# Channel norm ahead of a state-space layer: centering without the selector wait, affine step on VectorE, first tokens copied by VectorE and GpSimd

## Chip, cores and metric

The kernel runs on one core of a Trainium2 chip. The metric is the time of one execution in device microseconds; the number for the kernel before is the median of three executions.

## What is computed

The input `x` has shape (2, 32, 64, 64): two images of 32 channels and 4096 pixels. Four layers are applied in turn, each as `x = x + layer(group_norm(x))`, where the group norm has one group per channel:

- layer 0: an affine modulation by bicubically enlarged tables
- layer 1: a 3x3 neighbourhood attention with a small feed-forward part
- layer 2: a Mamba layer (selective state-space scan) over the 4096 pixels of an image
- layer 3: a modulated deformable 3x3 convolution

The change lies in the beginning of layer 2:

```python
xf = jnp.swapaxes(x.reshape(Bsz, d_model, L), 1, 2)
mu = jnp.mean(xf, axis=-1, keepdims=True)
var = jnp.mean(jnp.square(xf - mu), axis=-1, keepdims=True)
xn = (xf - mu) * jax.lax.rsqrt(var + 1e-05) * ln_w + ln_b
...
xz = xn @ W_in.T
xin, z = jnp.split(xz, 2, axis=-1)
xc = jnp.swapaxes(xin, 1, 2)
xc = jax.lax.conv_general_dilated(xc, conv_w[:, None, :], window_strides=(1,), padding=[(d_conv - 1, 0)], feature_group_count=d_inner)
u = jax.nn.silu(jnp.swapaxes(xc + conv_b[None, :, None], 1, 2))
```

So each pixel is normalized over its 32 channels (the channel norm), scaled by `ln_w` and `ln_b`, projected to 64 + 64 channels, and convolved causally with four taps along the pixels.

## The kernel before

All layers run in one launch. An image half (2048 pixels) of 32 channels takes 32 partitions, so `X` (128 x 2048, f32) holds both images. Work goes in four banks of 512 columns (`BANK`), the size of one PSUM bank; `PS` is the whole PSUM, eight banks. Each engine has its program written out by hand, in order, with semaphores between the engines; nothing is planned by a scheduler.

**The channel norm** (`norm_tensor`, `norm_scalar`, `norm_vector`, `norm_sync`). VectorE writes the group-normed `g` in four banks (L697) and signals `g_ready`. TensorE multiplies each bank by a constant matrix that takes off the channel mean (`center`, L647); ScalarE squares the result (`square`, L667); TensorE averages the squares over the 32 channels (`mean`, L654); ScalarE makes `exp(-0.5 * ln(var + eps))` of them (`inverse`, L671 and L673); VectorE multiplies the centered bank by that (L715, signal `normed`); ScalarE applies `ln_w` and `ln_b` and writes the result back into `g` (`affine`, L679, signal `xn_ready`). ScalarE's order is square 0, 1, inverse 0, square 2, inverse 1, affine 0, square 3, affine 1, inverse 2, 3, affine 2, 3. Before the first `center`, TensorE waits for `sel_in`: two loads that the sync queue issued at the layer's start (L631 the selectors of the later scan, 768 KB; L632 a slice of the output weights, 8 KB). VectorE waits for `sel_in` too, ahead of the cast of the selectors to bf16 (L717).

**The tokens.** `XN` (128 x 2 x 4096) holds the tokens four times, in four groups of 32 partitions, group j shifted by 3 - j pixels, so that one matmul does projection and convolution together. For image 0's first half, eight transfers fill it (L613): in two parts of 1024 pixels, four shifts each. The sync queue issues six of them (four for part 0 after two `xn_ready`, two for part 1 after four), ScalarE's queue the other two after its last affine. The other three halves are filled by twelve transfers of 256 KB each from the sync queue (L607), which follow in its order; then come the weights of layer 3.

**The projection** of image 0 (`project_first_tensor` and its partners). TensorE goes through four chunks of 1024 pixels. For chunk c it does two `u` banks (L1047), then for the chunk before `b_and_c` (L1068), then the `z` part (L977) and `delta(c)` (L1060, needs SiLU of both `u` banks). `u` banks 0 and 2 wait for `xn_part`, bank 4 for the transfers of the second half. ScalarE applies SiLU (L1092, L1096), for which a function table has to be loaded; VectorE takes up `delta` (L1125, L1126) and the residues (L1133, L1139). After that follows the scan: `helped_vector` (L1375 and on), with GpSimd making products (L1351).

One f32 matmul of 128 x 512 stands in the profile as two records, so x4 there is two matmuls.

## Time and profile before

| | |
|---|---|
| median of three executions | 970.76 us (969.5 to 970.99) |
| profiled execution, its own time | 967.44 us |
| its span in the trace | 965.6 us |
| mean granted TensorE clock | 0.79 |
| busy: TensorE / VectorE / ScalarE / GpSimd | 751.2 / 827.4 / 377.3 / 578.8 us |

The profile is of one execution. Times in its rows are microseconds from the start of the span unless marked ns. PE is TensorE's matmuls, PEld its weight loads, DVE VectorE, ACT ScalarE, POOL GpSimd, SP the sync queue (SPq, ACTq: what an engine's queue issues). "L647" is line 647 of the kernel. The granted clock is a share of 2.4 GHz. In a timeline a row has start, duration, engine, line, operation, out<-in, count, and in brackets how long the engine had been idle before, and what ended that.

### The profile page before, as it was taken

Reading aid. Unit: us, or ns where it says so; the run is one execution under the profiler, and the core shown is the slowest. Engines: PE = TensorE matmul, PEld = TensorE weight load, DVE = VectorE, ACT = ScalarE, POOL = GpSimd, SP = SyncE. Lnnn points to the kernel's source line nnn. Section 1 sums busy time; section 2 is a strip of 40 time slices with the busy share of each in tenths; the row PEclk is TensorE's granted clock in tenths of the full one; section 3 lists DMA queues with packets and bytes.
Section 4 is the critical chain, followed back from the end, with each engine's and each line's share of the span. In section 5 each row is a group of like instructions: output and inputs, shape, how many; then the busy total and the mean of one; then the engine's idle time right before and its main releaser. Section 6 shows DMA issues by size and latency. Waiting matters only on the chain.

```text
span 965.6 us, 8631 instructions
## 1 busy us (share of the span) xinstructions
PE 751.2 (78%) x2526; PEld 344.1 (36%) x2527; DVE 827.4 (86%) x1200; ACT 377.3 (39%) x530; POOL 578.8 (60%) x536
## 2 busy tenths in 40 slices
PE   3445958577777878589677897859289999999997
PEld 1122423111111225245333453424245544444443
DVE  4889845799899588899998989984999999999796
ACT  1130156655454446211111111101087668776730
POOL 1000200377664177777777777777777777777775
PEclk9765989787789988556666565657578999999899
DMA  5000018000000321121221222226484665554532
GB/s 128 0 0 1 0 37 174 4 0 1 0 1 0 79 65 50 49 53 47 52 52 49 52 52 52 52 73 163 95 199 118 150 149 131 138 132 117 117 75 60
DMA packets 33173, 66.71 MB, mean 69 GB/s; under 512 B 12432, under 2 KB 13712, under 8 KB 32144
## 3 DMA queue, kind: packets, MB, share of 16 engines
q1 hardware_dynamic: 17056, 32.92, 15.1%
q0 software_dynamic: 15360, 31.49, 12.7%
q10 hardware_dynamic: 720, 1.86, 0.9%
q8 instruction: 17, 0.28, 0.1%
q14 instruction: 20, 0.16, 0.0%
HBM read 54.95 MB, written 3.67 MB: 61 GB/s over the span
## 4 chain that ended last, share of the span: by engine, by line
DVE 37%; PE 20%; POOL 16%; issue 9%; ACT 2%; DMA 1%; DVEq 1%; POOLq 0%; SPq 0%; ACTq 0%
POOL got L826 15%; DVE scratch L1297 6%; DVE scratch L1375 5%; PE PS L1717 5%; PE PS L862 3%; DVE scratch L1703 3%; DVE PS L1294 3%; DVE scratch L1382 3%; DVE prodg L837 2%; PE PS L1250 2%; PE PS L1500 2%; PE PS L1235 2%; DVE scratch L1302 2%; DVE prodg L842 1%; DVE XN L1703 1%
## 5 line engine op out<-in xcount | busy, mean ns | idle before, releaser
L826 POOL DMA_INDIRECT got<-corner_table,idx_slot x405 | 395.3, 976 | 123.4 <-issue 119.8
L1235 PE MATMUL PS<-parts,selb 96*128 96x512 bf16 (+1 forms) x256 | 103.7, 521 | 91.4 <-DVE scratch L1297 41.9
L1717 PE MATMUL PS<-scratch,UZ 128*128 128x512 f32 (+1 forms) x288 | 135.6, 621 | 2.9 <-DVE scratch L1703 2.9
L862 PE MATMUL PS<-ln_g,w 128*128 128x32 f32 x576 | 108.7, 358 | 0.0
L862 PEld LDWEIGHTS PS<-ln_g,w 128*128 128x128 f32 x576 | 106.3, 285 | 0.0
L826 POOL DMA_INDIRECT got<-corner_table,idx_all x75 | 77.8, 1037 | 35.2 <-issue 21.7
L1250 PE MATMUL PS<-scratch,wt 128*64 128x512 f32 x256 | 97.6, 853 | 1.2 <-DVE scratch L1382 1.2
L868 ACT ACTIVATE G<-PS 128x32 f32 (+1 forms) x32 | 6.2, 195 | 231.2 <-PE PS L862 231.1
L1235 PEld LDWEIGHTS PS<-parts,selb 96*128 96x128 bf16 x256 | 20.0, 111 | 205.7 <-DVE scratch L1297 59.5
L1695 ACT ACTIVATE scratch<-UZ,knot 128x512 f32<-128x512 f32 (+1 forms) x128 | 81.6, 708 | 0.4
L1351 POOL TENSOR_TENSOR scratch<-scratch 128x1024 f32<-128x1024 f32 x16 | 37.6, 2351 | 71.0 <-DVE scratch L1366 48.5
L1717 PEld LDWEIGHTS PS<-scratch,UZ 128*128 128x128 f32 (+1 forms) x288 | 54.0, 196 | 72.8 <-issue 50.4
L1297 DVE TENSOR_TENSOR_SCAN scratch<-scratch,carry,PS 128x1024 f32<-128x1024 f32 x32 | 75.1, 2347 | 1.1
L1717 PE MATMUL PS<-XN,UZ 128*128 128x512 f32 x144 | 68.3, 625 | 1.9 <-DVE XN L1703 1.9
L1336 ACT ACTIVATE PS<-XN,negA 128x1024 f32<-128x1024 f32 x32 | 35.8, 1118 | 57.2 <-DVE scratch L1375 57.2
L341 POOL TENSOR_TENSOR X<-X,enh 128x512 f32<-128x512 f32 x4 | 5.1, 1279 | 87.9 <-DVE enh L462 87.9
L1275 ACT ACTIVATE scratch<-XN,negA 128x1024 f32 x32 | 35.8, 1144 | 34.7 <-DVE XN L1289 26.1
L1351 POOL TENSOR_TENSOR got<-scratch 128x1024 f32<-128x1024 f32 x16 | 38.7, 2419 | 17.2 <-ACT scratch L1329 17.1
L1703 DVE SCALAR_TENSOR_TENSOR XN<-XN 128x512 f32<-128x512 f32 (+1 forms) x72 | 45.4, 691 | 0.2
L1703 DVE SCALAR_TENSOR_TENSOR scratch<-scratch,XN 128x512 f32<-128x512 f32 (+1 forms) x72 | 45.4, 691 | 0.3
L1703 DVE SCALAR_TENSOR_TENSOR scratch<-scratch,UZ 128x512 f32<-128x512 f32 (+1 forms) x72 | 45.3, 690 | 0.3
L837 DVE TENSOR_TENSOR prodg<-got,PS 128x1152 f32<-128x1152 f32 x32 | 43.1, 1345 | 0.0
(357 smaller groups left out, 1303.1 us busy)
## 6 DMA issues: line engine op xcount, KB each, us to landing
UZ<-dense_rows SPq DMA_DIRECT2D x24, 512.0 KB, 5.7
got<-corner_table,idx_slot POOLq DMA_INDIRECT x405, 2.8
UZ<-dense_rows SPq DMA_DIRECT2D x96, 64.0 KB, 2.3
XN<-ln_g SPq DMA_DIRECT2D x6, 256.0 KB, 5.9
got<-corner_table,idx_all POOLq DMA_INDIRECT x75
X<-in_x SPq DMA_DIRECT2D x4, 256.0 KB, 5.0
corner_table<-scratch SPq DMA_DIRECT2D x2, 512.0 KB, 5.1
UZ<-scratch SPq DMA_DIRECT2D x4, 256.0 KB, 4.2
```

Of the source, the lines that this page charges most:

```text
L826: pool.indirect_dma_start(got[:, slot, tap, :, :].rearrange("p k c -> p (k c)"), None, tables[b], bass.IndirectOffsetOnAxis(ap=index[:, ta ...
L837: tell(v, nc.vector.tensor_tensor(prodg[:, 0:n, :, :].rearrange("p t k c -> p (t k) c"), got[:, slot, 0:n, :, :].rearrange("p t k c -> p ( ...
L862: last = nc.tensor.matmul(group_psum(slot), w3[:, t, :], colgs[slot][:, t * C:t * C + C], start=False, stop=(t == n - 1))
L1235: last = nc.tensor.matmul(PS[:, first + n, :], selb[:, which, j, :], parts[:, bass.ds(i * CHUNK + n * BANK, BANK)], start=True, stop=True)
L1250: last = nc.tensor.matmul(PS[64 * n:64 * n + 64, 4, :], wt[:, W_SUM:W_SUM + DI], dBC[:, j % 2, n * BANK:(n + 1) * BANK], start=False, stop ...
L1275: nc.scalar.activation(dA[:, j % 2, :], dl[:, bass.ds(i * CHUNK, CHUNK)], ACT.Exp, scale=negA[:, j:j + 1]).then_inc(sc["exp_done"], 1)
L1297: tell(v, nc.vector.tensor_tensor_scan(hs, dA[:, j % 2, :], banks(0, 2), carry[:, j:j + 1], ALU.mult, ALU.add), sc["h_done"], s + 3)
L1351: nc.gpsimd.tensor_tensor(dBu[j % 2], dus[c % 2], Bs[j % 2], ALU.mult).then_inc(sc["dbu_done"], 1)
L1375: tell(v, nc.vector.tensor_tensor_scan(hs, banks(6, 2), dBu[j % 2], carry[:, j:j + 1], ALU.mult, ALU.add), sc["h_done"], s + 3)
L1695: nc.scalar.activation(ramps[k][rows, j, :], loads[k][rows, 1, :], ACT.Relu, bias=knot[rows, j:j + 1]).then_inc(de["ramps"], 1)
L1703: nc.vector.scalar_tensor_tensor(ramps[k][rows, j, :], ramps[k][rows, j, :], 1.0, hats[k][rows, :], ALU.min, ALU.mult).then_inc(de["prods" ...
L1717: last = nc.tensor.matmul(PS[:, n % 4, :], steps[rows, j, :, :].rearrange("p b c -> p (b c)"), ramps[k][rows, j, :], start=(j == 0), stop= ...
```

## The change

TensorE no longer waits for `sel_in` before it centers. The affine step moves from ScalarE to VectorE, right behind the product of the same bank, as a `tensor_scalar` from `sq` to `g`. The eight token transfers of image 0's first half are replaced by sixteen copies of 32 x 512: per bank, VectorE copies shifts 2 and 3 behind its affine, GpSimd shifts 0 and 1 after `xn_ready` (new function `norm_gpsimd`, ahead of its work for the scan). TensorE's `u` banks 0 to 3 wait for both copies of their own bank, and for `z_bank(0)` for the last Exp; the waits for `rstd_done` and `normed` ahead of the projection go. The sync queue waits for all four `xn_ready` and goes straight to the second half's transfers. ScalarE's SiLU table is asked for by hand ahead of the chunk loop.

```diff
-        xn_part = [sem(f"xn_part{k}") for k in range(2)]
-
-        def load_part(engine, k, shifts):
+        xn_vector, xn_pool = sem("xn_vector"), sem("xn_pool")
+
+        def copy_tokens(ops, n, shifts, signal):
             for j in shifts:
-                engine.dma_start(XN[32 * j:32 * j + 32, 0, k * CHUNK + 3 - j:(k + 1) * CHUNK + 3 - j],
-                                 g[0:32, k * CHUNK:(k + 1) * CHUNK]).then_inc(xn_part[k], 16)
+                ops.tensor_copy(XN[32 * j:32 * j + 32, 0, n * BANK + 3 - j:(n + 1) * BANK + 3 - j],
+                                g[0:32, n * BANK:(n + 1) * BANK]).then_inc(signal, 1)
...
             sp.wait_ge(ln["zeroed"], 1)
-            for k in range(2):
-                sp.wait_ge(ln["xn_ready"], 2 * k + 2)
-                load_part(sp, k, range(4 - 2 * k))
+            sp.wait_ge(ln["xn_ready"], 4)
             sp.wait_ge(ln["sel_in"], 32)
+
+        def norm_gpsimd(pool):
+            pool.wait_ge(ln["zeroed"], 1)
+            for n in range(4):
+                pool.wait_ge(ln["xn_ready"], n + 1)
+                copy_tokens(nc.gpsimd, n, (0, 1), xn_pool)
...
-            pe.wait_ge(ln["sel_in"], 32)
             center(0), center(1), mean(0), center(2), mean(1), center(3), mean(2), mean(3)
...
-            def affine(n):
-                if n == 0:
-                    act.wait_ge(ln["zeroed"], 1)
-                act.wait_ge(ln["normed"], n + 1)
-                nc.scalar.activation(g[:, n * BANK:(n + 1) * BANK], sq_part(n), ACT.Identity, bias=V(V_LNB), scale=V(V_LNW)
-                                     ).then_inc(ln["xn_ready"], 1)
-
-            square(0), square(1), inverse(0), square(2), inverse(1), affine(0), square(3), affine(1), inverse(2), inverse(3)
-            affine(2), affine(3)
-            act.wait_ge(ln["xn_ready"], 4)
-            load_part(act, 1, (2, 3))
+            square(0), square(1), inverse(0), square(2), inverse(1), square(3), inverse(2), inverse(3)
...
             for n in range(4):
                 v.wait_ge(ln["rstd_done"], n + 1)
-                nc.vector.tensor_tensor(sq_part(n), PS[:, n, :], sq_part(n), ALU.mult).then_inc(ln["normed"], 1)
+                tell(v, nc.vector.tensor_tensor(sq_part(n), PS[:, n, :], sq_part(n), ALU.mult), ln["normed"], n + 1)
+                tell(v, nc.vector.tensor_scalar(g[:, n * BANK:(n + 1) * BANK], sq_part(n), V(V_LNW), V(V_LNB), ALU.mult, ALU.add),
+                     ln["xn_ready"], n + 1)
+                copy_tokens(nc.vector, n, (2, 3), xn_vector)
             v.wait_ge(ln["sel_in"], 32)
...
             def u_bank(n):
-                if n in (0, 2):
-                    pe.wait_ge(xn_part[n // 2], 16 * 4)
+                if n < 4:
+                    pe.wait_ge(xn_vector, 2 * n + 2)
+                    pe.wait_ge(xn_pool, 2 * n + 2)
                 elif n == 4:
                     pe.wait_ge(xn_in[0][1], 16 * 4)
...
             def z_bank(c):
+                if c == 0:
+                    pe.wait_ge(ln["rstd_done"], 4)
...
+            nc.scalar.preload_act_table_set("silu_and_others")
             for c in range(NCHUNK):
                 silu_u(2 * c), silu_u(2 * c + 1)
...
+                norm_gpsimd(pool)
                 for c in range(NCHUNK):
                     helped_gpsimd(pool, c)
...
                 norm_tensor(pe)
-                pe.wait_ge(ln["rstd_done"], 4)
-                pe.wait_ge(ln["normed"], 4)
                 project_first_tensor(pe)
...
                 output_vector(v, 0, (2, 3))
-                for k in range(2):
-                    v.wait_ge(xn_part[k], 16 * 4)
```

## Rows read from the trace of the kernel before

**Rows 1.** Chain of waits from 127.9 to 172: start, duration, what.
```profile
128.32 5.38 DMA wt<-in_wts
...
133.75 3.56 PE PS L647 x4
...
145.15 2.32 DMA XN<-ln_g
```
**Rows 2.** Timeline of TensorE, 147 to 162.
```profile
147.61 3.44 PE L1047 MATMUL PS<-XN,wx 128*128 128x512 f32 x4 [3.97 <-DMA XN<-ln_g]
...
151.98 1.98 PE L1060 MATMUL PS<-UZ,wdt 128*128 128x512 f32 x4
153.81 1.88 PE L1047 MATMUL PS<-XN,wx 128*128 128x512 f32 x4
...
160.16 1.88 PE L1047 MATMUL PS<-XN,wx 128*128 128x512 f32 x4
```
**Rows 3.** Timeline of VectorE, 130 to 188.
```profile
130.46 1.91 DVE L697 TENSOR_SCALAR ln_g<-X,rstd,nmrs 128x512 f32<-128x512 f32 x4
...
139.66 0.69 DVE L715 TENSOR_TENSOR scratch<-PS,scratch 128x512 f32<-128x512 f32 x1 [4.90 <-ACT scratch L673]
...
146.28 1.21 DVE L717 CAST selb<-scratch 96x2048 bf16<-96x2048 f32 x1
...
154.08 1.28 DVE L1125 TENSOR_SCALAR got<-PS,vec 128x1024 f32<-128x1024 f32 x1 [5.95 <-PE PS L1060]
...
185.36 2.35 DVE L1375 TENSOR_TENSOR_SCAN scratch<-PS,carry,scratch 128x1024 f32<-128x1024 f32 x1
```
**Rows 4.** Timeline of ScalarE, 138 to 150.
```profile
138.92 0.63 ACT L673 ACTIVATE scratch<-scratch 128x512 f32<-128x512 f32 x1
...
141.19 0.80 ACT L679 ACTIVATE ln_g<-scratch,vec 128x512 f32<-128x512 f32 x1
...
145.01 0.63 ACT L673 ACTIVATE scratch<-scratch 128x512 f32<-128x512 f32 x1
...
148.69 1.28 ACT L1092 ACT_TABLE_LOAD   x1 [1.47 <-issue]
```
**Rows 5.** Groups of one shape: total busy us, mean ns of one | idle before.
```profile
L697 DVE TENSOR_SCALAR ln_g<-X,rstd,nmrs 128x512 f32<-128x512 f32 x4 | 1.9, 543 | 0.0
...
L1578 DVE COPY scratch<-scratch 128x288 f32<-128x288 f32 x1 | 0.3, 310 | 0.0
...
L341 POOL TENSOR_TENSOR X<-X,enh 128x512 f32<-128x512 f32 x4 | 5.1, 1279 | 87.9 <-DVE enh L462 87.9
```
**Rows 6.** Windows: stretch, length, busy per engine, granted clock, DMA share, GB/s.
```profile
130.00:130.20 0.20, 0.00 (x0) 0.00 (x0) 0.13 (x1) 0.18 (x2) 0.00 (x0) 0.82 0.39 165
136.90:137.20 0.30, 0.30 (x2) 0.06 (x1) 0.00 (x0) 0.00 (x0) 0.00 (x0) 0.91 0.00 0
147.00:147.40 0.40, 0.00 (x0) 0.00 (x0) 0.40 (x1) 0.21 (x1) 0.00 (x0) 0.74 0.02 0
```
**Rows 7.** Timelines of VectorE and GpSimd where both are busy.
```profile
178.37 2.36 POOL L1351 TENSOR_TENSOR scratch<-scratch 128x1024 f32<-128x1024 f32 x1 [48.54 <-DVE scratch L1366]
178.44 1.22 DVE L1133 TENSOR_TENSOR scratch<-PS,parts 64x1024 f32<-64x1024 f32 x1 [0.21 <-ACT parts L1100]
179.58 2.22 DVE L1139 TENSOR_TENSOR parts<-scratch,parts 32x1024 bf16<-32x1024 f32 x1
...
184.12 1.20 DVE L1139 TENSOR_TENSOR parts<-scratch,parts 32x1024 bf16<-32x1024 f32 x1
...
322.89 1.34 DVE L1542 TENSOR_SCALAR XN<-X,rstd,nmrs 64x2048 f32<-64x2048 f32 x1
323.06 3.08 POOL L1605 TENSOR_SCALAR G<-X,rstd,nmrs 32x2016 f32<-32x2016 f32 x1 [14.90 <-DVE nmrs L1540]
```
**Rows 8.** Line 607 alone: sync queue's issues, ns min/median/max, and landing.
```profile
L607 SPq DMA_DIRECT2D XN<-ln_g x12: 588/1252/1311, 148.4 to 162.0; - x12
...
DMA to landing us min/median/max: 4.7/5.3/6.6
```

## The prediction

> **What bounds the kernel now.** I read the chain of waits first, in the stretch between the second and third layer [rows 1]. The reader is to see two transfers standing in a chain that otherwise consists of engine work. TensorE's first centering matmul starts at 133.75, when a small weight load has landed (128.32 + 5.38 = 133.70). And the projection starts at 147.61, when the last of four token transfers has landed (145.15 + 2.32 = 147.47).
>
> TensorE's timeline comes second [rows 2]: 3.97 us idle ahead of the projection at 147.61, and from then on it hardly pauses; `delta(0)` (L1060) starts at 151.98, banks 2 and 3 (L1047) at 153.81, bank 4 at 160.16. From there to about 172 TensorE sets the pace. What comes later (scan, sampling, output) waits engine on engine for this projection, and the loads of those stages are issued long ahead. So a microsecond won at the projection should arrive at the end.
>
> VectorE's timeline [rows 3] says when the head could start: the first normalized bank is written from 130.46 on, and the fourth is done at 132.37. ScalarE's [rows 4] says what runs between: squares, Ln, Exp and the affine step, almost without a gap, then a table load at 148.69.
>
> **The change part by part.**
>
> *Centering without the selectors.* A bank costs VectorE 0.54 [rows 5], so bank 0 is there at 130.46 + 0.54 = 131.00 and centering starts at 131.05 instead of 133.75: **2.70 us** earlier. The wait moves to nobody: only the selector cast at 146.28 [rows 3] needs what landed at 133.70. The clock does not change this. The granted clock fell to the lower level at about 130.1, after TensorE's last small matmul (mean 0.82 in 130.0 to 130.2), and came back at about 136.95, some 3.2 us after the centering began [rows 6]. At 131.05 it is low as well, so the first two centerings again run at 1.2 GHz, and the pattern moves as a whole.
>
> *Affine step off ScalarE.* Two affines of 0.7 to 0.8 stand ahead of the last Exp [rows 4]. The first Exp moves from 138.92 to 136.22, the last from 145.01 to 145.01 - 2.70 - 2 x 0.70 = 140.9 and ends at 141.55. The table load of 1.28, now written by hand in the same place, ends at about 142.9. If it were loaded twice, 1.28 more would fall on ScalarE, partly under the wait below; I take nothing for it and leave the rest to the range.
>
> *Affine and copies on VectorE.* The product (0.69, [rows 3]) started 0.74 after its Exp, so bank 0's starts at 136.96 and its affine at 137.70. The affine has the form of L697: 0.54. A copy of 32 x 512 lies between the 0.31 of a 288-element copy and the 0.54 of the 512-element form with two scalars [rows 5]; I take 0.40. One bank then costs VectorE 0.69 + 0.54 + 2 x 0.40 plus two hand-overs of 0.04, some 2.1.
>
> *Copies on GpSimd.* The trace has none. The nearest row is a GpSimd operation with one input over 32 partitions, 2016 elements in 3.08 [rows 7], or 0.78 for 512. But VectorE's one-input operation L1542 ran from 322.89 to 324.23; if GpSimd stood still until then, 1.91 were work, 0.49 for 512. The two-input form takes 1.28 for 512 [rows 5]. I take 0.60, near the row with one input, with 0.49 and 1.28 as ends.
>
> *Do the two engines get in each other's way?* VectorE's L1139, with two SBUF inputs, took 2.22 when it was issued at 179.58 while a GpSimd operation ran until 180.73, and 1.20 at 184.12 [rows 7]: the difference is close to that overlap of 1.15. So the two exclude each other for some operations. The Trainium skill ("SBUF — State Buffer", section "Who interferes with whom") states that a VectorE copy or tensor_scalar in its two-port mode and a GpSimd operation hold a shared pair of ports by turns, the second fully blocked; by that rule affine and copies queue with GpSimd's and the gain is the 6.5 us below, without it the 7.7 us of the first rival. The trace agrees for two-input operations, 2.22 against 1.20; for one input, L1542 against L1605 is compatible and no more.
>
> I take the exclusion [rows 7]. The product reads PSUM and one SBUF tile, as L1133 does, which ran its 1.22 from 178.44 wholly beside GpSimd [rows 7]; so it may overlap one GpSimd copy. Per bank: affine 0.58, VectorE copies 0.80, GpSimd copies 1.20, sum about **2.6**. Four banks from 137.70: the last GpSimd copy ends at 137.70 + 4 x 2.6 = **148.1**.
>
> *The projection.* Bank 0 is complete at 140.3, just after the last mean matmul; bank 1 at 142.9. The SiLU of bank 1 comes about 1.05 after its matmul starts and takes 0.69, so `delta(0)` could start at 144.7: 7.3 earlier. The clock should stay high, since the gap left is under 2 us where 3.5 us of idleness preceded the fall at 147.2 [rows 6]. Then bank 3 decides. Its matmul started one fast matmul (0.86) after 153.81, at 154.66; now it waits until 148.15. **6.5 us** earlier, and TensorE's run to 172 moves by that.
>
> *What gets late next.* VectorE has its last copy done at 147.5 and then the selector cast and memsets (1.85), so it takes up `delta(0)`'s result at about 149.6; before it was idle 5.95 there [rows 3]. It hands over at 152.1, where `delta(1)` wants it at 158.34 - 6.5 = 151.85. That quarter of a microsecond is inside the error. The sync queue loses two batches of token issues and starts image 0's second half when the last affine is done, at 146.1 instead of 148.4 [rows 8]. Bank 4 is wanted at 160.16 - 6.5 = 153.7. With four issues at the 0.6 of an empty queue and 5.3 to land, they are there at 146.1 + 1.8 + 5.3 = 153.2; at the 1.25 which is the median of the twelve, at 155.2.
>
> **Sum.** 967.44 (profiled execution) - 6.5 = 960.9. That execution lies 3.3 below the median of the three runs, so against the median: 970.76 - 6.5 = **964.3 us**.
>
> **The rivals.**
> 1. No exclusion between VectorE and GpSimd. Then VectorE's 2.1 per bank rules and bank 3 is complete at 145.6. The table load and two SiLUs decide: `delta(0)` at 144.3, gain 7.7: 963.1. For it: no row shows a one-input pair clearly blocked. Chance 0.15.
> 2. The second half of image 0 comes late: issues at 1.25 put it at 155.2, gain 5.0: 965.8. GpSimd copies of 0.78 end at 137.70 + 4 x 2.94 = 149.5 and give nearly the same, 5.2. For it: the median issue of 1.25; against: the queue is empty this time. Chance 0.13.
> 3. The change does not do what it says at the head, because something else still holds the centering. Then 2.7 is lost and bank 3 ends at 150.8: gain 3.8, 967.0. Against: the chain names the transfer alone. Chance 0.03.
> 4. GpSimd copies at the two-input price of 1.28: 3.94 per bank, bank 3 at 153.5, gain 1.2: 969.6. Against: one input and 32 partitions cost at most 0.78. Chance 0.07, and that is "no change".
> 5. Slower: GpSimd's copies between partition groups. The place is bank 3's wait; it decides when its copies end later than 154.6, that is from (154.6 - 137.7 - 4 x 1.38) / 8 = 1.42 us for one copy. At 2.0 the last ends at 159.2 and the kernel takes 4.6 more: 975.4. For it: eight copies in a row stand on the path where eight transfers ran beside each other. Against: 2.8 ns an element or more, where the recorded maximum for one input is 1.53. Chance 0.04.
>
> **How the numbers follow.** The main case keeps 0.58. A measurement of this kernel can tell about 0.2% or 1.9 us from no change. Faster by more: 0.58 + 0.15 + 0.13 + 0.03 = 0.89; within: 0.07; slower: 0.04. The range goes from the first rival less 0.9 for the spread of the runs (969.5 to 970.99), 962.2, to the third rival plus a little, 967.5. The fourth and fifth lie outside, with 0.11, and the tails take the rest.
>
> **What would show it.** In the changed profile: centering at about 131.05 and not at 133.75; no affine on ScalarE, and the SiLU table loaded by 143; GpSimd's eight copies, alone 0.5 to 0.6, with some of them (or VectorE's) stretched where they overlap, the last ending near 148; bank 3's matmul (fourth of the projection) starting just then; bank 4 without a wait before 154; and the first scan step, at 185.36 before [rows 3], near 179. It is wrong if GpSimd's copies take over a microsecond each, if nothing is stretched, if bank 4 waits for a transfer, or if the first scan step is 6 to 7 us earlier and the end is not.

## The result and the profile after

The kernel after takes **958.32 us** (957.25 to 958.47, four executions) against 970.13 (968.86 to 970.99, four executions) for the kernel before in the same comparison: ratio **0.9877** [0.986, 0.9894]. That is 11.8 us less where 6.5 were forecast; 958.32 lies below the range of 962.2 to 967.5. Four later comparisons, in which the kernel after ran unchanged or with one idle instruction more, gave 9.5, 8.7, 8.4 and 7.6 us, with times of 957.94 to 959.9. So part of the first difference is the spread of the kernel before, whose medians were 966.6 to 968.6 later. As a time the forecast misses without that too, as every execution of the unchanged kernel after (957.06 to 961.21) lies below the range. As a gain it is closer: the range, read against 970.76, allowed for up to 8.6, and 8.4 and 7.6 of the later gains lie within that.

| | after |
|---|---|
| profiled execution, its own time | 958.47 us |
| its span | 956.6 us |
| mean granted TensorE clock | 0.797 |
| busy: TensorE / VectorE / ScalarE / GpSimd | 747.8 / 834.3 / 374.3 / 582.6 us |

The layer's start (VectorE's BATCH_NORM_AGGREGATE) is at 128.30 in the profile of before and at 128.00 in that of after; differences of time are taken from there.

**The head.** TensorE's timeline of the kernel after, 128 to 156; it answers to [rows 1, 2]:

```profile
130.96 3.45 PE L651 MATMUL PS<-ln_g,mat 128*128 128x512 f32 x4 [1.80 <-DVE ln_g L690]
...
139.88 1.06 PE L1044 MATMUL PS<-XN,wx 128*128 128x512 f32 x2
142.36 1.10 PE L1044 MATMUL PS<-XN,wx 128*128 128x512 f32 x2 [1.42 <-POOL XN L613]
...
144.53 3.49 PE L1059 MATMUL PS<-UZ,wdt 128*128 128x512 f32 x4
147.86 1.88 PE L1044 MATMUL PS<-XN,wx 128*128 128x512 f32 x4
...
154.21 1.88 PE L1044 MATMUL PS<-XN,wx 128*128 128x512 f32 x4
```

Both transfers have left the chain: centering waits for VectorE's first bank alone, and bank 1 of the projection for GpSimd's copy. `delta(0)` took 3.49 here where it took 1.98 before [rows 2]. Bank 3's matmul is the second half of the row at 147.86, thus 148.72; it came straight behind bank 2's and waited for no copy. Bank 4 (154.21) has no wait.

ScalarE's timeline of the kernel after, 130 to 150, against [rows 4]:

```profile
140.80 0.63 ACT L676 ACTIVATE scratch<-scratch 128x512 f32<-128x512 f32 x1
141.45 1.28 ACT L1105 ACT_TABLE_LOAD   x1
```

VectorE's, 130 to 182, against [rows 3]:

```profile
136.76 0.69 DVE L708 TENSOR_TENSOR scratch<-PS,scratch 128x512 f32<-128x512 f32 x1 [2.10 <-ACT scratch L676]
137.49 0.55 DVE L709 TENSOR_SCALAR ln_g<-scratch,vec 128x512 f32<-128x512 f32 x1
138.07 1.17 DVE L613 COPY XN<-ln_g 32x512 f32<-32x512 f32 x2
139.26 0.69 DVE L708 TENSOR_TENSOR scratch<-PS,scratch 128x512 f32<-128x512 f32 x1
...
149.04 1.28 DVE L1125 TENSOR_SCALAR got<-PS,vec 128x1024 f32<-128x1024 f32 x1
...
179.36 2.35 DVE L1375 TENSOR_TENSOR_SCAN scratch<-PS,carry,scratch 128x1024 f32<-128x1024 f32 x1
```

and GpSimd's, 136 to 180:

```profile
138.21 1.49 POOL L613 COPY XN<-ln_g 32x512 f32<-32x512 f32 x2 [8.69 <-DVE ln_g L709]
...
145.62 1.61 POOL L613 COPY XN<-ln_g 32x512 f32<-32x512 f32 x2 [0.90 <-DVE ln_g L709]
```

Counted from the layer's start, centering, the first product, the last Exp and the table load stand within about 0.2 of the working. A bank takes 139.26 - 136.76 = 2.50, and GpSimd is done at 147.23. The copies of line 613 by engine, ns min/median/max:

```profile
L613 POOL COPY XN<-ln_g x8: 692/716/861, 138.2 to 146.5; 32x512 f32<-32x512 f32 x8
```

and on VectorE:

```profile
L613 DVE COPY XN<-ln_g x8: 420/569/718, 138.1 to 146.0; 32x512 f32<-32x512 f32 x8
```

The reader is to see two lengths on VectorE: the first copy of a bank takes 0.42; the second takes 0.72, and a GpSimd copy is under way when it starts.

**The clock**, windows of the kernel after: stretch, length, busy per engine, granted clock, DMA share, GB/s.

```profile
144.00:144.20 0.20, 0.20 (x4) 0.00 (x0) 0.20 (x1) 0.18 (x1) 0.17 (x1) 0.98 0.00 0
144.20:144.40 0.20, 0.20 (x2) 0.00 (x0) 0.17 (x2) 0.00 (x0) 0.20 (x1) 0.50 0.00 0
144.40:147.40 3.00, 3.00 (x6) 1.32 (x5) 2.87 (x5) 0.60 (x1) 1.87 (x3) 0.50 0.20 44
147.50:148.00 0.50, 0.50 (x2) 0.23 (x2) 0.50 (x1) 0.00 (x0) 0.00 (x0) 0.89 1.11 229
```

It fell to the lower level at 144.2, while TensorE was at work again behind its wait of 1.42, and came back at about 147.6. Nearly all of `delta(0)` ran at 1.2 GHz. It was so in all eight profiles in which the program up to `delta(0)` is that of the kernel after: 3.48 to 3.68.

**Behind the head.** The first scan step came 51.36 after the layer's start instead of 57.06, 5.7 earlier; the span is 9.0 shorter. Of the missing 3.3, 0.3 lies ahead of the layer's start (128.30 against 128.00); the other 3.0 has to lie behind the first scan step. In layer 3 GpSimd issues 480 indirect gathers (L826 before, L822 after), 240 for each image, some 1.25 apart. The second to fourth of the kernel before, in GpSimd's timeline:

```profile
340.23 0.97 POOL L826 DMA_INDIRECT got<-corner_table,idx_all  x1 [0.30 <-issue]
341.50 1.53 POOL L826 DMA_INDIRECT got<-corner_table,idx_all  x1 [0.30 <-issue]
343.33 1.68 POOL L826 DMA_INDIRECT got<-corner_table,idx_all  x1 [0.30 <-issue]
```

and VectorE's over the same stretch:

```profile
335.22 0.72 DVE L1562 STREAM_TRANSPOSE scratch<-PS 128x512 f32<-128x512 f32 x1 [7.00 <-PE PS L1500]
...
341.46 0.75 DVE L1582 TENSOR_TENSOR XN<-XN 128x576 f32<-128x576 f32 x1
...
342.24 0.46 DVE L1583 TENSOR_SCALAR XN<-XN 128x576 f32<-128x576 f32 x1
342.74 1.36 DVE L1585 SCALAR_TENSOR_TENSOR XN<-XN 128x1152 f32<-128x1152 f32 x1
344.13 0.76 DVE L1586 TENSOR_SCALAR XN<-XN 128x1152 f32<-128x1152 f32 x1
```

The gathers of the kernel after, from the second on:

```profile
333.33 0.94 POOL L822 DMA_INDIRECT got<-corner_table,idx_all  x1 [0.30 <-issue]
334.58 0.99 POOL L822 DMA_INDIRECT got<-corner_table,idx_all  x1 [0.30 <-issue]
335.87 0.98 POOL L822 DMA_INDIRECT got<-corner_table,idx_all  x1 [0.30 <-issue]
337.15 1.19 POOL L822 DMA_INDIRECT got<-corner_table,idx_all  x1 [0.30 <-issue]
```

and VectorE's operations beside them:

```profile
328.31 0.72 DVE L1562 STREAM_TRANSPOSE scratch<-PS 128x512 f32<-128x512 f32 x1 [6.65 <-PE PS L1500]
...
333.37 0.31 DVE L1567 TENSOR_SCALAR XN<-XN 128x288 f32<-128x288 f32 x1
333.72 0.31 DVE L1568 TENSOR_SCALAR XN<-XN 128x288 f32<-128x288 f32 x1
334.06 0.34 DVE L1569 TENSOR_SCALAR XN<-XN 128x288 f32<-128x288 f32 x1
...
334.79 0.75 DVE L1582 TENSOR_TENSOR XN<-XN 128x576 f32<-128x576 f32 x1
...
335.58 0.46 DVE L1583 TENSOR_SCALAR XN<-XN 128x576 f32<-128x576 f32 x1
...
337.46 0.76 DVE L1586 TENSOR_SCALAR XN<-XN 128x1152 f32<-128x1152 f32 x1
```

Before, L1583 and L1586 start 0.74 and 0.80 after a gather's start, and each of these gathers ends 0.33 and 0.12 after that operation's end (342.70 and 343.03; 344.89 and 345.01). After, L1583 starts as a gather ends, and L1586 0.31 into one, which is 0.2 longer. L1582, which has two inputs, differs too: before, it is under way when the third gather starts (it began 0.04 earlier) and ends 0.82 ahead of that gather's end; after, it starts 0.21 into a gather, which takes 0.99. From the first gather to the eleventh it is 14.53 before and 13.54 after.

### The profile page after: what moved, and what is told of

It is laid out like the page before. It is cut to its first block, busy times and chain, and to the rows that moved or that the text cites. A ratio compares the mean times of both kernels' runs of the same rounds, so it can differ in the third digit from the quotient of the medians.

```text
span 956.6 us, 8638 instructions
## 1 busy us (share of the span) xinstructions
PE 747.8 (78%) x2526; PEld 342.8 (36%) x2527; DVE 834.3 (87%) x1212; ACT 374.3 (39%) x526; POOL 582.6 (61%) x544
## 3 DMA queue, kind: packets, MB, share of 16 engines
q10 hardware_dynamic: 624, 1.59, 0.7%
## 4 chain that ended last, share of the span: by engine, by line
DVE 35%; PE 22%; POOL 17%; issue 9%; ACT 2%; DMA 1%; DVEq 1%; POOLq 0%; ACTq 0%
POOL got L822 15%; PE PS L1717 7%; DVE scratch L1297 6%; DVE scratch L1375 6%; PE PS L858 3%; DVE PS L1294 3%; DVE scratch L1382 3%; DVE scratch L1703 2%; DVE prodg L833 2%; PE PS L1250 2%; PE PS L1500 2%; DVE scratch L1302 2%; PE PS L1235 1%; DVE prodg L838 1%; PE PS L1487 1%
## 5 line engine op out<-in xcount | busy, mean ns | idle before, releaser
L822 POOL DMA_INDIRECT got<-corner_table,idx_slot x405 | 393.2, 971 | 123.4 <-issue 120.4
L822 POOL DMA_INDIRECT got<-corner_table,idx_all x75 | 77.8, 1037 | 34.8 <-issue 21.6
L1235 PEld LDWEIGHTS PS<-parts,selb 96*128 96x128 bf16 x256 | 19.8, 110 | 208.1 <-DVE scratch L1297 60.4
L1717 PEld LDWEIGHTS PS<-scratch,UZ 128*128 128x128 f32 (+1 forms) x288 | 54.0, 196 | 72.8 <-issue 50.1
L1717 PE MATMUL PS<-XN,UZ 128*128 128x512 f32 x144 | 65.2, 601 | 0.0
```

The lines of the kernel that those rows point to most:

```text
L822: pool.indirect_dma_start(got[:, slot, tap, :, :].rearrange("p k c -> p (k c)"), None, tables[b], bass.IndirectOffsetOnAxis(ap=index[:, ta ...
L1235: last = nc.tensor.matmul(PS[:, first + n, :], selb[:, which, j, :], parts[:, bass.ds(i * CHUNK + n * BANK, BANK)], start=True, stop=True)
L1717: last = nc.tensor.matmul(PS[:, n % 4, :], steps[rows, j, :, :].rearrange("p b c -> p (b c)"), ramps[k][rows, j, :], start=(j == 0), stop= ...
```

## The experiments

The open question of the first runs was why the time fell by more than the head. Theory 1 is that the surplus is chance, stretched instructions that differ from execution to execution. Theory 2 is that it belongs to the program; from the second group on it reads: VectorE's one-input operations collide with GpSimd's gathers (the collision theory). The expectations name L1583 and L1586; which operations it is by the traces follows at the end of the second group. Theory 3, tried once, puts it down to the place of GpSimd's instructions in its program.

One table has what the timelines of all profiled executions say, in us: from the layer's start to the first scan step; from there to the first gather; from the first gather to the eleventh; image 0's 240 gathers, start of the first to start of the last.

```
                        head   to 1st  1st-11th  image 0
before                 57.06  153.43     14.53   312.28
before_again           57.63  153.76     14.53   311.14
before_later           57.60  153.77     14.54   311.17
before_idle_copies     57.68  153.70     14.53   312.41
center_only            54.69  153.42     14.53   312.34
before_later2          57.71  151.71     13.70   309.58
after                  51.36  152.52     13.54   309.36
after_again            51.46  153.33     13.54   308.98
after_later            51.69  153.35     13.71   308.67
after_third            51.57  153.34     13.53   308.95
after_fourth           51.71  153.33     13.54   307.36
after_collide          51.68  153.36     13.59   308.84
after_collide2         51.35  152.32     14.57   309.53
after_delay            59.41  151.32     13.54   309.55
after_sel_wait         53.71  151.77     13.55   310.45
warm                   50.78  153.38     13.53   309.91
warm_cast_later        51.03  152.66     13.53   309.00
vector_copies          54.01  153.15     13.55   310.23
after_transfers        57.72  155.28     13.52   310.06
```

### Does the end follow the head?

**Both kernels again, and the head of after delayed.** The first two runs are the two kernels unchanged.

> The kernel before, unchanged, traced a second time. Known so far: the change moved the first scan step of image 0 by 6.0 us (185.36 to 179.36), but the span by 9.0 and the median by 11.8. Theory 1 (the rest comes from slips in GpSimd's chain of 480 gathers, which differ between executions of one and the same program): first to last gather takes something else than 618.2 here, by a microsecond or more, and the span moves with it. Theory 2 (the rest belongs to the program, not to the execution): first to last gather within 0.5 of 618.2, first scan step at 185.4, ratio to the kernel before 1.000.

> The changed kernel, unchanged, traced a second time. Theory 1: first to last gather differs from 616.0 by a microsecond or more. Theory 2: within 0.5 of 616.0, first scan step at 179.4. Both: the time stays 10 to 13 us below that of before.

```diff
+                for _ in range(6):
+                    vchain(v, nc.vector.memset(prodg[:, :, :, :], 0.0))
```

> The changed kernel with six VectorE memsets of 1152 elements each (about 6.5 us together) ahead of the first scan step; they write a tile that is overwritten later. The first scan step comes near 185.9, as late as before the change. Theory 2 in the form that the rest belongs to the program and not to when the scan starts: about 958.3 + 6.5 = 964.8. Rival (the rest hangs on the time at which the later stages run): back at 970, a loss of 10 or more for a delay of 6.5.

967.79, 957.94 and 967.49 us against 967.47 measured beside them: ratios 0.9997 [0.998, 1.0014], 0.9911 [0.9886, 0.9936] and 1.0003 [0.9986, 1.0021]. From the first gather to the last it was 617.45 (618.2 in the first profile) and 614.49 (616.0): the second differs by the microsecond or more that Theory 1 asks for, so part of the chain does vary from one execution to the next. The six memsets ahead of the first scan step moved it by 8.0 (59.41 against 51.46), and the time by 9.5; in the profiled executions the first gather came 5.9 later and the span was 7.9 longer. So the end loses what the head loses, to within some 2 us. But the first eleven gathers kept the 13.54 of the kernel after, though the head was later than before. So this pattern goes with the program and not with the hour at which the scan begins, and chance alone does not explain it.

**Centering without the wait, alone**, in the kernel before.

```diff
-            pe.wait_ge(ln["sel_in"], 32)
```

> The kernel before with one wait less: TensorE centers without waiting for the selectors; affine and token transfers as before. Working of the prediction: centering 2.7 earlier, everything to the first scan step moves by 2.7 (near 182.7), time 970.1 - 2.7 = 967.4. Rival (ScalarE's or the transfers' part absorbs it): first scan step at 184 or later, time within 1 us of before. If something beyond the head is added again, the time falls by more than 4.

966.09 us, 0.9986 [0.9968, 1.0004]. The head is 2.4 to 2.9 shorter than in the two executions of the kernel before, as the 2.70 of the working has it; 1.4 of it shows in the medians, within an interval of -0.4 to 3.1. The gathers are those of before, 14.53.

### What stretches the gathers?

**VectorE a little later against the gathers, in either kernel.** Memsets of 384 elements (before) and 896 (after) a partition stand ahead of the second positions pass:

```diff
+                if b == 0:
+                    vchain(v, nc.vector.memset(prodg[:, 0:3, :, :], 0.0))
```

> The kernel before with one VectorE memset of 384 elements (about 0.45 us, into a tile that is overwritten later) ahead of the second half of the sampling positions of image 0 (ahead of L1562's second pass). GpSimd's first gather does not wait for it, so VectorE's operations there come later against the gathers by that much. Theory (gathers 3 and 4 took 1.53 and 1.68 instead of 0.97 because VectorE's one-input operations L1583 and L1586 ran just then): both gathers fall back to about 1.0, first to last gather falls by about 1 us (617.6 to 616.5), and the time falls by 0.5 to 1.5 although VectorE got more work. Rival (those two gathers are long for a reason of their own, as code or index loading): they stay at 1.5 to 1.7 and the time stays or rises.

> The changed kernel with a VectorE memset of 896 elements (about 1.0 us) in the same place. Theory of the collision: L1583 and L1586 now fall into gathers again (third or fourth and fifth), which become 1.3 to 1.7 long; first to last gather rises by about 1, the time by 0.5 to 1.5. Rival: the gathers stay at 0.95 to 1.2, the time within 0.5 of 957.9.

967.43 and 959.9 us against 968.59: 0.9991 [0.9972, 1.001] and 0.9911 [0.9879, 0.9944]. Neither decided anything. Ahead of that pass VectorE waited 0.42 (before) or 0.77 (after) for TensorE; the memset ran in that wait and moved what follows by less than 0.1 and by 0.2.

**The same with 896 elements in the kernel before, with Theory 3 tried beside it.** The second kernel has GpSimd's eight copies and waits in the kernel before, into unused memory.

> The kernel before with a VectorE memset of 896 elements (0.81 us) where the earlier one of 384 had been covered by VectorE's wait of 0.42 for TensorE; the second pass of L1562 now starts about 0.4 later against the first gather, as in the changed kernel. Theory of the collision: gathers 3 and 4 fall from 1.53 and 1.68 to about 1.0, first to last gather by 1. Theory 3 (their place in GpSimd's program): unchanged at 1.5 to 1.7.

```diff
+            for n in range(4):
+                pool.wait_ge(ln["xn_ready"], n + 1)
+                for j in range(2):
+                    nc.gpsimd.tensor_copy(spare[32 * n:32 * n + 32, j * BANK:(j + 1) * BANK], g[0:32, n * BANK:(n + 1) * BANK]).then_inc(l3["w3_zero"], 1)
...
+                norm_gpsimd(pool)
```

> The kernel before with GpSimd making eight copies of 32 x 512 at the place where the change has them, into a tile that nothing reads; the tokens still come by transfers. Theory 3: GpSimd's program is now as long ahead of the gathers as with the change, so gathers 3 and 4 take about 1.0 each, and first to last gather falls by about 1 (617.6 to 616.5), the time by 0.5 to 1.5, with more work. Rival: they stay at 1.53 and 1.68, no gain.

The first gave 964.93 us against 966.84, 0.9984 [0.9967, 1.0001], the second 968.35, 1.0006 [0.9987, 1.0025]. GpSimd's timeline of the first:

```profile
340.59 1.08 POOL L826 DMA_INDIRECT got<-corner_table,idx_all  x1 [0.30 <-issue]
341.97 0.98 POOL L826 DMA_INDIRECT got<-corner_table,idx_all  x1 [0.30 <-issue]
343.25 1.19 POOL L826 DMA_INDIRECT got<-corner_table,idx_all  x1 [0.30 <-issue]
```

With VectorE 0.43 later against the gathers (its 576-element operation 3.88 after the first gather's start, not 3.45) the kernel before has the gathers of after: 13.70 for the first eleven, 309.58 for image 0's. With the idle copies it keeps 14.53 and 312.41. So the place in GpSimd's program is not it; VectorE's phase is. The time of the first says less: its profiled execution also took 2.0 less from the scan to the first gather (151.71), which has nothing to do with the gathers.

**The reverse: the stretched gathers brought back into the kernel after.** Memsets of 1152 and 768 elements a partition ahead of the second positions pass, with the kernel after beside it.

```diff
+                if b == 0:
+                    vchain(v, nc.vector.memset(prodg[:, :, :, :], 0.0))
+                    vchain(v, nc.vector.memset(prodg[:, 0:6, :, :], 0.0))
```

> The kernel after with two idle memsets on VectorE (1152 and 768 elements a partition, 1.8 us together by 1.2 and 0.8) ahead of the second positions pass of image 0's first chunk, so that VectorE's one-input copies at L1583 and L1586 of the kernel before (one number on in the kernel after) fall again on GpSimd's gathers. Collision theory: of the first ten gathers at least two are stretched by 0.3 or more, as the 1.53 and 1.68 in the kernel before; image 0's 240 gathers take 310.5 to 312.5 instead of 309.4, and the time is 1 to 2 us above the unchanged kernel after in this call. If the collisions are of no account (the gain behind the head is luck of the executions), image 0's gathers stay at 309 to 310 and the two times agree within 0.7 us; the added 1.8 us itself is on VectorE where it waited for the gathers anyway.

> The kernel after unchanged, a third time, as the measure for the two others of this call. Both theories: 957 to 961 us, first scan step 51.4 after the layer's start, image 0's gathers 308.7 to 309.6.

960.83 against 959.56 us (before: 968.0), 0.9917 [0.9891, 0.9943] and 0.991 [0.9885, 0.9935]. The expectation missed: the shift was 1.36, L1586 (L1583 before) began at 339.59 just as one gather ended, and was 0.17 into the next when it ended. The two-input operation ahead of it (L1585, 338.80) began 0.30 into the gather at 338.50, which took 1.08. The pair of 1.53 and 1.68 did not come. That the time was 1.3 higher without one stretched gather says how little medians of five or six executions decide here.

With the second memset cut to 384:

> As the run with the memsets of 1152 and 768 elements, which shifted VectorE against the gathers by 1.36 and put its 576-element copy (0.46) into the 0.30 between two gathers, so that it hit none; now 1152 and 384, for a shift of 1.0. Collision theory: the 576-element copy starts about 0.75 after the start of a gather, as 342.24 against 341.50 in the kernel before, and that gather takes 1.4 to 1.6 in place of 0.97; the next one is hit by the 1152-element copy and takes 1.5 to 1.7; image 0's gathers take 310.0 to 311.5 in place of 309, and the time is 1 to 2 above the unchanged kernel. If these gathers stay below 1.2 although the copies run in their second half, the collision theory falls.

> The kernel after unchanged, the measure for the run with the memsets: both theories 957 to 961 us, the first ten gathers at 0.95 to 1.2 each, image 0's gathers 308.7 to 309.6.

GpSimd's timeline of the kernel with the memsets:

```profile
335.61 1.53 POOL L822 DMA_INDIRECT got<-corner_table,idx_all  x1 [0.30 <-issue]
337.44 1.68 POOL L822 DMA_INDIRECT got<-corner_table,idx_all  x1 [0.30 <-issue]
```

and VectorE's:

```profile
335.57 0.75 DVE L1585 TENSOR_TENSOR XN<-XN 128x576 f32<-128x576 f32 x1
...
336.35 0.46 DVE L1586 TENSOR_SCALAR XN<-XN 128x576 f32<-128x576 f32 x1
...
338.24 0.76 DVE L1589 TENSOR_SCALAR XN<-XN 128x1152 f32<-128x1152 f32 x1
```

0.74 and 0.80 after a gather's start, and 1.53 and 1.68 for the gathers: the four numbers of the kernel before to the hundredth; L1585 again starts 0.04 ahead of its gather. That VectorE's phase makes and unmakes the stretched pair is shown in both directions. Its price is 1.0 at the eleventh gather. At the end it is less clear: image 0's gathers took 309.53 against 307.36 in the kernel beside it, but 308.7 to 309.4 in the other executions of the kernel after; the time was 960.84 against 959.0 us, 0.9942 [0.9918, 0.9965] against 0.9918 [0.9897, 0.9939], intervals that overlap.

**Which of VectorE's operations it is.** These runs move all of VectorE's operations together, so they cannot tell L1582 from L1583, or L1585 from L1586 (numbers of the kernel before). The traces can. Two gathers of the kernel before, each with one VectorE operation under way at its start:

```profile
383.37 1.22 DVE L1201 TENSOR_TENSOR scratch<-PS,parts 64x1024 f32<-64x1024 f32 x1 [1.57 <-ACT parts L1157]
383.66 0.94 POOL L826 DMA_INDIRECT got<-corner_table,idx_all  x1 [0.30 <-issue]
...
384.51 1.20 DVE L1207 TENSOR_TENSOR parts<-scratch,parts 32x1024 bf16<-32x1024 f32 x1
384.91 1.63 POOL L826 DMA_INDIRECT got<-corner_table,idx_all  x1 [0.30 <-issue]
```

Both operations have two inputs. L1201 reads one of them from PSUM, and the gather takes its usual 0.94. L1207 reads both from SBUF, and the gather takes 1.63 and ends 0.83 after it, with no other VectorE operation beside it. This is the rule in the nineteen profiles. Of the 494 gathers over 1.25, 477 started while VectorE was in an operation with two inputs and none of them in PSUM, and 431 of these ended 0.81 to 0.83 after it. None of the 3571 gathers that started under an operation of VectorE with several inputs of which one is in PSUM (0.15 or more of it still to come) took over 0.96. And an operation with both inputs in SBUF that began less than 0.03 ahead of the gather left it at 0.94, so a few hundredths of phase decide. The other 17 long ones lie beside the one-input L1542 of 1.35; the one of the kernel before ends 0.12 after it.

So the collision is real, but the one-input operations are not its main part. The gather of 1.53 ends 0.82 after L1582 (342.21), as L1207's does. For the gather of 1.68, 0.82 after L1585 (344.10) would be a length of 1.59; it ends 0.12 after L1586 instead, which adds the last 0.09. L1583 is not needed to explain anything.

### The parts of the change, one by one

**The selector wait put back into the kernel after.**

```diff
+            pe.wait_ge(ln["sel_in"], 32)
```

> The changed kernel with TensorE's wait for the selectors put back. Centering starts at 133.75 again, 2.7 to 2.8 later. Working of the prediction: all that follows moves by 2.7, first scan step near 182.1, time about 957.9 + 2.7 = 960.6. Rival (the wait for the low clock at the first delta matmuls takes it up): first scan step less than 1.7 later.

961.86 us, 0.9928 [0.99, 0.9955], 2.0 above the kernel after with the idle memset, measured beside it; the head is 2.0 to 2.4 longer, though the first gather comes only 0.4 to 1.6 later in this one profile. TensorE's timeline:

```profile
134.75 3.78 PE L651 MATMUL PS<-ln_g,mat 128*128 128x512 f32 x4 [4.04 <-DMA wt<-in_wts]
...
149.04 1.98 PE L1060 MATMUL PS<-UZ,wdt 128*128 128x512 f32 x4
```

The wait costs about 2 and not 2.70 here, for `delta(0)` ran at the higher clock (1.98) and gave some of it back.

**TensorE kept busy in its wait for bank 1's copies**, by two more matmul pairs whose results are overwritten; in a second kernel also the selector cast moved behind VectorE's first `delta`.

```diff
+                if n == 1:
+                    pe.wait_ge(ln["normed"], 2)
+                    for _ in range(2):
+                        nc.tensor.matmul(PS[:, 1, :], ident, mat[:, 0:4, :].rearrange("p k c -> p (k c)"), start=True, stop=True)
```

> The changed kernel with two extra matmuls (results not used) in TensorE's gap between the first two projection banks, so that TensorE is not idle from 141.0 to 142.4. Theory: the fall of the granted clock at 144.3 came after that idle time; without it the first delta matmuls run at the higher clock (1.9 instead of 3.4 us), the projection's fourth bank starts at about 147.4 when GpSimd's last copy is there, instead of 148.72, and the time falls by about 1.3 (to 956.6). Rival (the clock falls all the same): delta stays at 3.4, no gain.

> The kernel after with two extra matmul pairs on TensorE while it would wait for the copies of bank 1 (their results are overwritten), and with the selector cast moved behind VectorE's first preactivation. The variant with the matmuls alone brought the first scan step 50.8 after the layer's start and no shorter time, because delta(1) waited 0.5 for VectorE. If that wait was VectorE's lateness by the cast, the first scan step is now 50.0 to 50.4 after the layer's start and delta(1) does not wait; if the end follows the head, the time is 1.0 to 1.4 below the unchanged kernel after. If the chain of gathers sets its own end, whatever the head wins below 51.4 is not seen: within 0.5 us.

TensorE's timeline of the first:

```profile
145.10 1.98 PE L1063 MATMUL PS<-UZ,wdt 128*128 128x512 f32 x4
...
152.31 1.95 PE L1063 MATMUL PS<-UZ,wdt 128*128 128x512 f32 x4 [0.52 <-DVE XN L1130]
```

With the pairs the clock did not fall and `delta(0)` took 1.98. The head became 50.78, 0.6 to 0.9 less, and no more, since `delta(1)` now waited 0.52 for VectorE. 959.62 us against 959.9 for the kernel after with the idle memset: no difference. With the cast moved, `delta(1)` did not wait, but the head was 51.03 where 50.0 to 50.4 had been expected: in this execution the clock came back later in the centering, so that VectorE's first product came 9.74 after the layer's start and not 8.76. The time, **957.37 us** (957.11 to 957.7, four executions), is the lowest of all, 2.2 below the kernel after measured beside it (958.13 to 960.17, five); 0.5 of it is in the head, and the rest was not traced to the edit. 0.9894 [0.9865, 0.9924] against before.

**All copies on VectorE, none on GpSimd.**

```diff
-                copy_tokens(nc.vector, n, (2, 3), xn_vector)
+                copy_tokens(nc.vector, n, (0, 1, 2, 3), xn_vector)
...
-                norm_gpsimd(pool)
```

> The changed kernel with all four copies of a bank on VectorE and none on GpSimd, whose program is then that of before. Undisturbed copies took 0.42, so a bank costs VectorE 0.69 + 0.55 + 4 x 0.40 + 0.1 = 2.9 instead of 2.51. With the exclusion (GpSimd's copies had held VectorE up by turns) the last copy comes at 136.76 + 4 x 2.9 = 148.4, near the 147.2 of now, and the first scan step within 0.5 of the changed kernel's 179.4; without it the changed kernel should have been done at 2.1 per bank and this one is 3 us later in the head. Theory 3 (gathers 3 and 4 of the kernel before, 1.53 and 1.68, are long because of where they lie in GpSimd's program): they are long again here, first to last gather about 1 longer than with the change. Rival (they depend on VectorE's timing beside them): about 1.0 as in the changed kernel.

961.69 us, 0.9936 [0.9912, 0.996]. VectorE's timeline, the copies of one bank:

```profile
140.07 1.77 DVE L613 COPY XN<-ln_g 32x512 f32<-32x512 f32 x4
```

and TensorE's:

```profile
145.00 1.13 PE L1043 MATMUL PS<-XN,wx 128*128 128x512 f32 x2 [1.98 <-DVE XN L613]
...
147.62 3.78 PE L1058 MATMUL PS<-UZ,wdt 128*128 128x512 f32 x4
```

Four copies with nobody in the way take 1.77, 0.44 each with the gap behind it. A bank is then 141.87 - 138.76 = 3.11 (VectorE's products) against 2.50 with both engines: the split is worth 0.6 per bank, not half of the copies. The expectation for the head (within 0.5 of the kernel after) missed: it is 2.3 to 2.7 longer, and `delta(0)` again ran at the lower clock. The gathers are those of after (13.55) although GpSimd copies nothing.

**The eight transfers in place of the copies**, the rest of the change kept.

```diff
-                copy_tokens(nc.vector, n, (2, 3), xn_vector)
...
+                sp.wait_ge(ln["xn_ready"], 2 * k + 2)
+                load_part(sp, k, range(4 - 2 * k))
...
+            load_part(act, 1, (2, 3))
```

> The changed kernel with the eight token transfers of before in place of all copies; centering and affine stay changed. From the second affine's end near 139.9, four issues of 0.58 and 2.32 to land give the first projection matmul at about 144.2 instead of 139.88; the first scan step then lies between the kernel before (57.4 after the layer's start) and the changed one (51.4): about 53.5 to 54. Time about 2 to 3 above the changed kernel. Rival (the copies give nothing, since banks 1 and 3 and the low clock decide): first scan step below 52.

964.08 us, 0.9954 [0.993, 0.9978]. The median says little: five of twelve executions took 958.2 to 959.8, as long as with copies, and seven 964.1 to 968.4; the profiled one is of the latter. There the projection waited 4.06 for the transfers until 146.10, TensorE ran at the lower clock up to 154.5, and the head was 57.72, where 53.5 to 54 had been expected. What the copies are worth against transfers is left open by this; no short execution of it was profiled. The gathers, 13.52, are again those of after: what the programs with this pattern share is the affine step on VectorE.

## Why the prediction was wrong

By its own steps:

- **Centering, 2.70 earlier:** right but for 0.2. It starts 2.96 after the layer's start, forecast 2.75, and 5.45 before.
- **The affine step off ScalarE:** right. The last Exp starts 12.80 after the layer's start (12.6), the table is loaded by 14.73 (14.6).
- **Copies and exclusion, 2.6 per bank:** right in kind and near in size, 2.50, the last GpSimd copy done 19.23 after the layer's start (19.8). The step left open whether one-input copies block each other; 0.42 alone against 0.72 beside GpSimd shows that they do. The price of 0.60 for a GpSimd copy, a guess between bounds, was right: seven of the eight idle copies in the kernel before took 0.60 to 0.61, and beside VectorE's copies they take 0.69 to 0.86. That the sum came near is partly luck, for it queued all four copies of a bank, while the engines overlap in part: the four take 1.63 (138.07 to 139.70), their lengths alone add up to 2.04, and the bank is VectorE's own row of product, affine and two copies. The Trainium skill ("SBUF — State Buffer", section "Who interferes with whom") says that of a VectorE copy in its two-port mode and a GpSimd operation the second fully blocks; the trace agrees in that the second VectorE copy takes 0.30 longer. The first rival falls.
- **"The clock should stay high":** wrong. It fell at 144.2, `delta(0)` took 3.49, and bank 3 came at 148.72, set by that and not by the copies. Cost: the 0.6 to 0.9 that the run with extra matmuls won back at the head. So the head moved by 5.7 (first pair of profiles), 5.9 by the means of the executions with an unchanged head, in place of 6.5. In the run with the extra matmuls, where the clock stayed high, it was 6.3 to 6.9.
- **What gets late next:** VectorE took up `delta(0)` 21.04 after the layer's start (21.3), and bank 4 had no wait at 154.21; the second and third rivals did not come about. The quarter of a microsecond at `delta(1)` was real as soon as `delta(0)` ran fast: 0.52.
- **"So a microsecond won at the projection should arrive at the end":** this is the step that failed. The microseconds do arrive, as far as medians tell (8.0 of delay cost 9.5; 2.0 to 2.4 cost 2.0), but not they alone. The step took the stages behind the scan as a chain that only shifts. In them, GpSimd's gathers and VectorE's operations run side by side and hold each other up according to their phase, and the change altered the phase: image 0's gathers take 3.1 less.

What the surplus consists of, by the table, over the executions with an unchanged head (four of before, five of after; two and one of them with idle instructions added): the head 57.49 - 51.56 = 5.9; scan to first gather, by medians, 153.73 - 153.33 = 0.4; image 0's gathers 311.75 - 308.66 = 3.1. Sum 9.4; what the sum leaves out, ahead of the layer and behind image 0's gathers, takes some 0.6 back, as the mean spans differ by 8.8. The five comparisons gave 11.8, 9.5, 8.7, 8.4 and 7.6, a mean of 9.2. The 3.1 is all in the gathers' own lengths: the idle time between image 0's 240 is 72.8 to 72.9 in each of these nine profiles, and 18 or 19 of them take over 1.25 before, 14 to 16 after. Of the 3.1, 1.0 is the stretched pair at the third and fourth gather, shown by taking it out of the one kernel and putting it into the other. The other 2.1 are stretched gathers further on, some of which differ between executions of one kernel (image 0's 240 took 307.4 to 309.4 in the kernel after); no run moved them one by one. The rest of the first 11.8 was in the kernel before, which took 970.13 there and 966.6 to 968.6 later.

The Trainium skill ("SBUF — State Buffer", section "SBUF: two separate sides") says that while VectorE runs an operation in its two-port mode, GpSimd is locked out and "cannot write the descriptors" of a DMA from its queue. The trace agrees for one-input operations at a gather's end: the gather of 1.68 ends 0.12 after L1586, and so does the one of 1.19 in the kernel after. Which mode an operation ran in, and what part of a gather is held up, no run shows; and most of the stretched time stands beside two-input operations. Not every one-input operation costs a gather something: three one-input operations of 0.31 that began 0.04, 0.39 and 0.73 into the gather at 333.33 of the kernel after left it at 0.94; instead the third was itself 0.34 long.

Two things stay open. The 0.35 by which VectorE's first positions pass follows TensorE's L1500 sooner (idle 6.65 against 7.00) is in every profile with the affine step on VectorE and in none without. It brings the first gather forward while VectorE's second pass stays where it was, and so it is the shift of phase. It arises on VectorE and not on TensorE: in all nineteen profiles VectorE's wait for L1500 ends 5.49 after L1500's first matmul starts, and the pass begins 0.05 after that with the affine step on VectorE and 0.40 without. What fills the 0.35 was not found. And the price of the stretched pair at the end lies between nothing and 2 us.

## What to carry to other kernels

Where the end is set by a long chain of DMAs issued on GpSimd, the forecast of a change far ahead of it needs a look at that chain: which of its issues start under a VectorE operation with two inputs in SBUF, and whether the change moves one against the other. A shift of the whole is not safe to assume even where no instruction of the later stage was touched. And a gap of TensorE that the change leaves open (0.22 and 1.42 here) is to be priced at either clock, with the next matmul at 1.98 and at 3.49, before it is called harmless.

## What the runs showed of the hardware that was not expected

- A gather issue on GpSimd of 0.94 that starts while VectorE is in an operation with two inputs from SBUF mostly ends 0.82 after that operation (431 of 477 long ones), which makes 1.53 or 1.63 of it; under a two-input operation that reads PSUM it stays below 0.96 (3571 gathers). A one-input operation can hold up its end: 1.68 and 1.19, each 0.12 after such an operation.
- The granted clock fell at 144.2 in the middle of TensorE's work, after waits of 0.22 and 1.42, and `delta(0)` took 3.48 to 3.68 in eight profiles, but 1.98 in three others whose program differs a little ahead of it (the selector wait, the extra matmuls with and without the cast moved).
- A 32 x 512 f32 copy takes 0.42 alone on VectorE and 0.60 alone on GpSimd; when both engines copy, VectorE's takes 0.42 or 0.72, by whether a GpSimd copy is under way at its start, and GpSimd's 0.69 to 0.86.
